# Spreading mixture weights over the partitions: row-copying DMAs instead of a selector matmul

**Trace summary.** How to read it: one execution, slowest core, us unless ns; L and a number is a source line. 1 busy time by engine, 2 the same in 40 slices (tenths; PEclk the granted TensorE clock), 3 DMA queues, 4 the chain that set the end, 5 groups by cost and what they waited for, 6 DMA issues and landing times.

```text
span 681.9 us, 13447 instructions
## 1 busy us (share of the span) xinstructions
PE 600.5 (88%) x4105; PEld 537.6 (79%) x4105; DVE 495.8 (73%) x1490; ACT 466.5 (68%) x1450; POOL 387.0 (57%) x758
## 2 busy tenths in 40 slices
PE   0778999999999999999999865899999885199995
PEld 0567889999989999999999755587878675199995
DVE  5899999999999999999999976754554676200111
ACT  5798999999999999999999973532222462122221
POOL 2589988888878878887777616800100134712222
PEclk9989999999999999999999996999999998589998
DMA  8852000000000000000004206550000570481000
GB/s 306 315 82 44 1 1 2 1 2 2 1 1 2 1 1 2 2 1 1 1 2 170 103 0 255 170 180 1 1 0 1 209 316 32 127 232 59 17 18 16
DMA packets 17480, 45.74 MB, mean 67 GB/s; under 512 B 2519, under 2 KB 11299, under 8 KB 14977
## 3 DMA queue, kind: packets, MB, share of 16 engines
q1 hardware_dynamic: 15296, 39.63, 16.5%
q0 software_dynamic: 2112, 5.25, 3.3%
HBM read 40.13 MB, written 7.10 MB: 69 GB/s over the span
## 4 chain that ended last, share of the span: by engine, by line
PE 45%; DVE 28%; POOL 16%; issue 6%; ACT 3%; DMA 1%; POOLq 0%; DVEq 0%; SPq 0%; ACTq 0%
PE PS L1370 8%; PE PS L1520 6%; DVE heads L857 5%; PE PS L1388 5%; PE PS L1531 5%; DVE st L850 5%; POOL sm L434 5%; PE PS L1243 4%; PE PS L1246 3%; PE PS L1270 3%; DVE nmax L844 2%; PE PS L1284 2%; PE PS L1262 2%; PE PS L1293 2%; DVE prob L863 1%
## 5 line engine op out<-in xcount | busy, mean ns | idle before, releaser
L434 POOL TENSOR_TENSOR sm<-sm,consts 128x6 f32<-128x6 f32 (+3 forms) x76 | 119.9, 1577 | 6.0
L422 POOL TENSOR_TENSOR sm<-st 128x6 f32<-128x6 f32 (+3 forms) x76 | 19.1, 251 | 171.9 <-DVE st L1080 92.4
L1243 PE MATMUL PS<-WL,XQ 128*128 128x256 f32 x384 | 100.8, 298 | 10.8 <-DVE WL L835 8.5
L561 ACT ACTIVATE prob<-PS,nmax 128x128 f32<-128x128 f32 x256 | 96.6, 468 | 7.8 <-DVE nmax L844 7.5
L1243 PE MATMUL PS<-WH,XQ 128*128 128x256 f32 x384 | 95.5, 284 | 0.0
L857 DVE TENSOR_SCALAR heads<-heads,sm 128x128 f32<-128x128 f32 x320 | 90.4, 351 | 1.2 <-POOL sm L434 1.0
L1243 PEld LDWEIGHTS PS<-WL,XQ 128*128 128x128 f32 x384 | 73.8, 192 | 12.7 <-issue 8.8
L850 DVE BATCH_NORM_STATS2 st<-heads 128x6 f32<-128x128 f32 x384 | 80.2, 277 | 3.8 <-ACT heads L549 2.7
L595 ACT ACTIVATE CAT<-PS,rsm 128x128 bf16<-128x128 f32 x256 | 79.0, 473 | 3.4 <-PE PS L1284 3.0
L1243 PEld LDWEIGHTS PS<-WH,XQ 128*128 128x128 f32 x384 | 74.1, 193 | 0.0
L561 ACT ACTIVATION_READ_ACCUMULATOR prob<-PS,nmax 128x1 f32 x256 | 72.9, 308 | 0.0
(11 more groups left out here) (195 smaller groups left out, 1564.9 us busy)
## 6 DMA issues: line engine op xcount, KB each, us to landing
WI<-wiwo SPq DMA_DIRECT2D x8, 1024.0 KB, 9.0
WO<-wiwo SPq DMA_DIRECT2D x8, 1024.0 KB, 10.9
wraw<-wqkv SPq DMA_DIRECT2D x7, 768.0 KB, 9.7
W<-w SPq DMA_DIRECT2D x3, 1408.0 KB, 8.1
WX<-wkvx SPq DMA_DIRECT2D x8, 256.0 KB, 10.2
WP<-wproj POOLq DMA_DIRECT2D x4, 512.0 KB, 5.3
ein<-zeros SPq DMA_DIRECT2D x16, 80.6 KB, 1.9
eres<-zeros SPq DMA_DIRECT2D x16, 80.0 KB, 1.9
```

Source lines behind the costliest of these rows:

```text
L434: tt(rows(8, 1), rows(9, 1), const(0, 1), ALU.pow).then_inc(hrstd, 1)
L561: last = nc.scalar.activation(prob[:, g % 2, j], pS[:, j], ACT.Exp, bias=nmax[:, g % 2, j:j + 1], accum_out=psum_[:, g % 2, j:j + 1])
L1243: mm(pP[:, at // 512, at % 512:at % 512 + 256], XQ[:, b % 2, t, k], W[:, g, k, at:at + 256], start=(k == 0 and W is WL), stop=(k == KD - 1 ...
```

**Starting point.**

- time, median of 3 runs: 686.32 us (684.98 to 687.38)
- profiled execution: 683.75 us, its span 681.9 us
- TensorE matmul busy, whole span: 600.5 us (88%)
- VectorE / ScalarE / GpSimd busy: 495.8 (73%) / 466.5 (68%) / 387.0 (57%)
- mean granted TensorE clock: 0.964
- 410 to 425 us, just ahead of the layer: TensorE busy, granted clock: 8.31 of 15 us, 0.63
- 440 to 530 us, the layer: TensorE busy in each 10 us: 10.00
- 470 to 480 us: VectorE / ScalarE busy: 4.52 / 2.46 of 10 us
- share of the DMA engines, 440 to 450 / 450 to 460 / 460 to 530 us: 0.53 / 0.60 / 0.00 to 0.01

**Reference program.**

```python
scores = jnp.einsum('btd,ed->bte', x, Wg)
topk_s, topk_i = jax.lax.top_k(scores, 2)
probs = jax.nn.softmax(topk_s, axis=-1)
onehot = (topk_i[..., None] == jnp.arange(E)).astype(x.dtype)
w = jnp.einsum('btk,btke->bte', probs, onehot)
for e in range(E):
    h = jax.nn.silu(x @ W1[e].T) * (x @ W2[e].T)
    y = y + w[..., e:e + 1] * (h @ W3[e].T)
```

**Change tried.** The selector, its input and its matmuls go, and the weights are no longer split in high and low parts. They are transposed as before, copied from PSUM to WTE (8 x 1,024), and stored to a DRAM buffer. For each step one or two DMAs (one for each expert that has rows in the tile) read an expert's row of 512 values and write it to every partition of that expert in one of four SBUF buffers (WT), from which VectorE's product reads it. Buffer v % 4 is loaded for step v once the product of step v - 4 is done. The stores of zeros move behind the loads of step 4 in SyncE's order, the third expert's weights behind those of step 12. ScalarE no longer waits for SEL.

```diff
+        def row_segments(j):
+            cuts = sorted({P * j, P * j + P} | {H0 * e for e in range(E0) if P * j < H0 * e < P * j + P})
+            return [(a // H0, a - P * j, b - P * j) for a, b in zip(cuts, cuts[1:])]
+
+        def weights_landed(v):
+            return 16 * sum(len(row_segments(w % NJ)) for w in range(v % WT_BUFS, v + 1, WT_BUFS))
...
-            sp.wait_ge(Z["zeroed"], 1)
-            for e in range(E1):
-                for h in range(2):
-                    at = CAP * e + HALF * h
-                    sp.dma_start(ein[at:at + HALF], zeros[0:HALF, :]).then_inc(ein_zero, 16)
-                    sp.dma_start(eres[at:at + HALF], zeros[0:HALF, 0:DM]).then_inc(ein_zero, 16)
-            sp.wait_ge(Z["w12h"], NJ)
-            sp.wait_ge(Z["w12l"], NJ)
-            expert_weights(3)
+            sp.wait_ge(Z["w_te"], 1)
+            sp.dma_start(wrow, WTE[:, :]).then_inc(Z["w_row"], 16)
+            sp.wait_ge(Z["w_row"], 16)
+            for v in range(NBLK * NJ):
+                blk, j = divmod(v, NJ)
+                wait(sp, Z["hh_raw"], v - WT_BUFS + 1)
+                for e, p0, p1 in row_segments(j):
+                    sp.dma_start(WT[p0:p1, v % WT_BUFS], wrow[e:e + 1, TB * blk:TB * blk + TB].broadcast_to([p1 - p0, TB]))\
+                        .then_inc(wt_in[v % WT_BUFS], 16)
+                if v == 4:
+                    sp.wait_ge(Z["zeroed"], 1)
+                    (the 32 stores of zeros, as above)
+                if v == NJ + 1:
+                    sp.wait_ge(Z["w12h"], NJ)
+                    sp.wait_ge(Z["w12l"], NJ)
+                    expert_weights(3)
...
-            act.wait_ge(Z["sel_done"], 1)
...
-            tt(w8[:, :, :], oh8[:, 0], oh8[:, 1], ALU.add).then_inc(*step_of("w_done"))
-            dve.wait_ge(*after("w_done"))
-            nc.vector.tensor_copy(w8h[:, :, :], w8[:, :, :]).then_inc(*step_of("w_hi"))
-            dve.wait_ge(*after("w_hi"))
-            nc.vector.tensor_copy(w8p[:, :, 0], w8h[:, :, :].bitcast(F32))
-            tt(w8p[:, :, 1], w8[:, :, :], w8h[:, :, :].bitcast(F32), ALU.subtract).then_inc(Z["w_parts"], 1)
-            dve.wait_ge(Z["sel_in_s"], 16)
-            nc.vector.tensor_copy(SEL[:, :], selraw[:, :]).then_inc(Z["sel_done"], 1)
+            tt(w8[:, :, :], oh8[:, 0], oh8[:, 1], ALU.add).then_inc(Z["w_done"], 1)
...
-                last = nc.vector.tensor_copy(WTE[:, TB * h:TB * h + TB], PS[0:16, 5 + h])
+                last = nc.vector.tensor_copy(WTE[:, TB * h:TB * h + TB], PS[0:E0, 5 + h])
...
-                dve.wait_ge(Z["wt_done"], v + 1)
-                tt(tB[:, v % 2], tB[:, v % 2], PS[:, 4 + v % 2], ALU.mult).then_inc(Z["hh_raw"], 1)
+                dve.wait_ge(wt_in[v % WT_BUFS], weights_landed(v))
+                tt(tB[:, v % 2], tB[:, v % 2], WT[:, v % WT_BUFS], ALU.mult).then_inc(Z["hh_raw"], 1)
...
-            def weights(v, blk, j):
-                if v >= 2:
-                    pe.wait_ge(Z["hh_raw"], v - 1)
-                mm(PS[:, 4 + v % 2], SEL[:, P * j:P * j + P], WTE[:, TB * blk:TB * blk + TB], start=True, stop=True)\
-                    .then_inc(Z["wt_done"], 1)
...
             inputs(2, 0, 2)
             pe.wait_ge(Z["w_te"], 1)
-            pe.wait_ge(Z["sel_done"], 1)
-            for v in range(2):
-                weights(v, 0, v)
...
-                if v + 2 < NBLK * NJ:
-                    weights(v + 2, (v + 2) // NJ, (v + 2) % NJ)
```

More of the change, by code:

```diff
@@ L39, with flamingo @@
 ROW = DM + 2
+WT_BUFS = 4
 TABLE_COLS = dict(mask=3 * P, iota_e=E1, tri=P, token=NB)
 NTABLE = sum(TABLE_COLS.values())
-def flamingo(nc, x_in, ctxT_in, params_in, wqkv_in, wkvx_in, wproj_in, ident_in, w12_in, w3_in, wg_in, sel_in,
+def flamingo(nc, x_in, ctxT_in, params_in, wqkv_in, wkvx_in, wproj_in, ident_in, w12_in, w3_in, wg_in,
              table_in, ctx_in, wqkv1_in, gw_in, wiwo_in, out):
@@ L186, in flamingo @@
         w8 = over("w8", [P, NB, 8])
-        w8p = over("w8p", [P, NB, 2, 8])
-        w8h = over("w8h", [P, NB, 8], F32R)
         tri = over("tri", [P, P], BF16)
@@ L197, in flamingo @@
         NTL = place("NTL", [P, KD, NB * P], F32R, at=slot_rest + 4 * KD * NB * P)
-        WTE = over("WTE", [16, NB * P], F32R)
-        SEL = over("SEL", [16, HID], F32R)
-        selraw_at = at
+        WTE = over("WTE", [E0, NB * P])
+        WT = over("WT", [P, WT_BUFS, TB])
         sA = over("sA", [P, 2, TB])
@@ L207, in flamingo @@
         assert at <= nc.sbuf_usable_end, at
-        selraw = place("selraw", [16, HID], F32, at=selraw_at)
         CTX = place("CTX", [P, NB, DM], F32, at=ctx_at)
@@ L235, in flamingo @@
         ein = nc.dram_tensor("ein", [E1 * CAP, ROW], F32, kind="Internal").ap()
+        wrow = nc.dram_tensor("wrow", [E0, NB * P], F32, kind="Internal").ap()
         eres = nc.dram_tensor("eres", [E1 * CAP, DM], F32, kind="Internal").ap()
@@ L267, in flamingo @@
         LATER = NB
-        names = """ident_in_s w12_in_s w3_in_s wg_in_s sel_in_s table_in_s ctx1_in_s wqkv1_in_s gw_in_s w12h w12l n_T
-            nt_raw nt_hi nt_lo scores_done gap_done gap_exp w_parts w_T w_te sel_done w3h w3l hh_raw hh_hi wt_done ab_done silu_done tb_done
+        names = """ident_in_s w12_in_s w3_in_s wg_in_s table_in_s ctx1_in_s wqkv1_in_s gw_in_s w12h w12l n_T
+            nt_raw nt_hi nt_lo scores_done gap_done gap_exp w_done w_T w_te w_row w3h w3l hh_raw hh_hi ab_done silu_done tb_done
             hh_done y_done x2_done qkv_done val_done qk_ev v_ev s1_done masked nmax1 exp1 rinv1 pn1 t1_done evt1
@@ L275, in flamingo @@
         wiwo_in_s = wx_in
+        wt_in = [sem(f"wt_in{i}") for i in range(WT_BUFS)]
         fo_out = [sem(f"fo_out{r}") for r in range(2)]
@@ L370, in _ @@
             sp.wait_ge(res_done, NB)
-            sp.dma_start(selraw[:, :], sel_in).then_inc(Z["sel_in_s"], 16)
             sp.dma_start(WQ1[:, :, :], wqkv1_in).then_inc(Z["wqkv1_in_s"], 16)
@@ L375, in _ @@
             expert_weights(2)
-            sp.wait_ge(Z["zeroed"], 1)
-            for e in range(E1):
-                for h in range(2):
-                    at = CAP * e + HALF * h
-                    sp.dma_start(ein[at:at + HALF], zeros[0:HALF, :]).then_inc(ein_zero, 16)
-                    sp.dma_start(eres[at:at + HALF], zeros[0:HALF, 0:DM]).then_inc(ein_zero, 16)
-            sp.wait_ge(Z["w12h"], NJ)
-            sp.wait_ge(Z["w12l"], NJ)
-            expert_weights(3)
+            sp.wait_ge(Z["w_te"], 1)
[9 more added lines that the diff above has]
+                    sp.wait_ge(Z["zeroed"], 1)
+                    for e in range(E1):
+                        for h in range(2):
+                            at = CAP * e + HALF * h
+                            sp.dma_start(ein[at:at + HALF], zeros[0:HALF, :]).then_inc(ein_zero, 16)
+                            sp.dma_start(eres[at:at + HALF], zeros[0:HALF, 0:DM]).then_inc(ein_zero, 16)
+                if v == NJ + 1:
+                    sp.wait_ge(Z["w12h"], NJ)
+                    sp.wait_ge(Z["w12l"], NJ)
+                    expert_weights(3)
             sp.wait_ge(Z["y_done"], NBLK * NJ)
@@ L1404, in _ @@
                 inputs(v, 0, v)
-            pe.wait_ge(Z["w_parts"], 1)
+            pe.wait_ge(Z["w_done"], 1)
             for i in range(NB):
-                last = nc.tensor.transpose(PS[0:16, 5 + i // 4, P * (i % 4):P * (i % 4) + P],
-                                           w8p[:, i].rearrange("p a e -> p (a e)"), ident[:, :])
+                last = nc.tensor.transpose(PS[0:E0, 5 + i // 4, P * (i % 4):P * (i % 4) + P], w8[:, i], ident[:, :])
             last.then_inc(Z["w_T"], 1)
@@ L1607 @@
                              p <= q, p + P * np.arange(NB)[None, :]], axis=1).astype(np.float32)
-    expert_of = (np.arange(HID)[None, :] // H0 == np.arange(16)[:, None] % E0).astype(np.float32)
     wi, wo = a["L1_ffn_wi"], a["L1_ffn_wo"]
@@ L1614 @@
         "wg": a["L0_ffn_Wg"].reshape(E0, KD, P).transpose(2, 1, 0),
-        "sel": expert_of, "table": tables, "ctx": a["ctx_2048"],
+        "table": tables, "ctx": a["ctx_2048"],
         "wqkv1": np.stack([a[f"L1_xattn_W{n}"].T for n in "QKV"], axis=1),
```

**Forecast.** TensorE was taken as the dense layer's limit. 12.4 us saved, less 0.8 at the start and 4 of stall, is 7.6, plus perhaps 0.5: 678.2 us. Range: no stall (674) to a stall with some clock loss.

**After the run.** Faster: a run takes 1.2% less time than it did.

The changed kernel took 677.54 us (676.02 to 679.01) beside 685.65 us for the kernel before (684.07 to 687.38): ratio 0.9881, 95% interval 0.9847 to 0.9915. So it is 6 to 8 us faster; the two intervals overlap, so that the difference between the two comparisons is not clear of noise.

The account below looks back on a forecast made before the run.

Parts of the forecast that it names:

- The price of one selector matmul: In each dense-layer step, the selector matmul costs TensorE about 0.6 us: 0.97 us with it, 0.35 without.
- All 20 of them: The 20 selector matmuls inside the loop, about 0.6 us each, take 12.4 us in all off TensorE's path.
- The start: Start of the dense layer: WTE ready perhaps 2.5 us earlier, yet the first mixing matmul about 0.8 us later.
- Store and load: Before the first product: a DRAM write of about 2 us, then a 256 KB load of about 3 us.
- TensorE's stall before step 5: Step 5's load waits behind 17 us of zero-store issues on SyncE, idling TensorE about 4 us, once.
- The strongest way to a slower kernel: TensorE's new gaps (3 to 4 us each) drop its clock to 0.5, costing about 13 us: 691 us; chance of slower 0.07.
- What follows the layer just shifts: Work behind the dense layer only moves in time; no saving or cost was put on it.
- the third expert's weights, moved behind step 12: Later loads have four steps of 4.2 us of lead, and moving these weights doesn't break that.

**Why the prediction was right, and where its steps were not.**

The kernel became 6 to 8 us faster because TensorE, which is the limit of the dense layer, no longer runs a 16-row matmul in each step. With such matmuls put back into the changed kernel, unread, it took 690.1 us instead of 677.5, and the stretch from the mixing of step 5 to the last was 70.95 us, to the hundredth that of the kernel before, instead of 62.85: 8.1 us in one stretch. Fourteen of them lie in it, worth 0.63 us each by the distance of steps (4.81 against 4.18 us), which makes 8.8. The other 0.7 us came back as longer steps of the changed kernel in three places: 4.29 us behind the stall of step 5, 4.58 where the second block of tokens begins, and 3.82 instead of 3.66 for the last.

Point by point:

- The price of one selector matmul was read as about 0.6 us, from the distance between its neighbours and not from its own duration. It is 0.63 us. Right, and the most important term.
- All 20 of them were counted, 12.4 us. That is a little too much even where nothing else stands in the way: with the store to DRAM and the wait for the load left out (and with them the true mixture weights) and the stores of zeros spread over eight steps, TensorE had neither a stall of more than 0.4 us nor a clock loss, and first to last mixing was 81.56 us instead of 92.22, 10.7 less for 19 such matmuls, which at 0.63 us make 12.0. In the kernel as changed, the five between the first mixing and step 5 gave nothing: that stretch is 21.86 us against 21.27 before, since there the chain of store, load and SyncE's 32 stores of zeros sets the pace.
- The start, that is the first mixing matmul, was forecast 0.8 us later. Counted from SyncE's first issue once the first attention is done it came 28.51 us behind it (28.65 in a second trace) against 27.74 before: 0.8 to 0.9 us later. The sum is right though its parts were off against each other. Store and load took 1.8 and 4.0 us where about 2 and 3 had been put, and WTE, the transposed weights, was ready 4 us earlier, not 2.5; counted from that issue it was 3.2 us. Where the loads need not wait for WTE and its store, the first mixing comes 4.1 us earlier than in the changed kernel.
- TensorE's stall before step 5, whose load stands behind the stores of zeros, was forecast at 4 us, with the load landing near 461 and TensorE wanting it at 459. The load landed at 461.0, but the stall was 1.2 us (2.2 in a second trace). This is the term that was mis-sized. What was missing from it stood in another sentence, as the way to a slower kernel: the gap before the first mixing did bring the clock to 0.5, so that steps 0 and 1 took 2.3 us more (1.7 in the second trace) and TensorE came to step 5 later. The prediction set the clock loss against the sum as a cost of its own and gave it a small chance, where it happened and disappeared in the stall behind it: loss and stall together are 3.5 and 3.9 us in the two traces. With the gap filled by unread matmuls the stall was 3.24 us, near the 4 that had been worked out without clock loss.
- The strongest way to a slower kernel was that each of two new gaps leaves TensorE at half speed for some 13 us. That did not come: after the first gap the clock was back 5.0 us after work began, and the second gap of 1.2 us did not bring it down.
- What follows the layer just shifts: 148.1 us from the last mixing to the end, 148.3 before. Right, within a scatter of 1.6 us (149.7 in a second trace of the changed kernel); so is that the third expert's weights, moved behind step 12, make no product wait.

The total of 678.2 us came within a microsecond of both measurements, 677.54 and 677.45, and that is in part luck. The saving, forecast at 8.1 us, was 8.1 by one comparison and 6.4 by the other: the kernel before took 685.65 and 683.85 us there, less than the 686.32 from which the forecast subtracts. In the sum two wrong terms (a clock loss of 2.3 us left out, a stall about 2 to 3 us too long) stand for the same time: both are ways to read one moment, the landing of step 5's load. That moment was forecast to the microsecond, though its parts were not: WTE earlier than forecast by 1.5 us, the first load longer by 1.0.

**What to carry to other kernels.**

Where an operand moves from a matmul to a DMA, ask for two moments before adding up costs: when the first load lands, and when the first load lands that stands behind other work in the same issuing queue. In this kernel what TensorE saved before the later of them was lost (five selector matmuls fewer from the first mixing to that of step 5, and yet 21.86 us instead of 21.27), and 2.3 us of clock loss there cost nothing in the end. The two losses hid each other, so that spreading the stores of zeros gave 1.2 us, filling TensorE's gap with unread matmuls cost 1.9, and both together gave 3.1. Filling the early gap alone did harm because the later one grew to 3.24 us and brought the clock down where no wait stood behind it. Here the later wait was the one to remove first.

**What the runs showed of the hardware that was not expected.**

- A 512-column matmul of 16 rows between matmuls of 128 rows costs 0.63 us, both when it read the selector and WTE and when it read slices of two other tiles. One of 128 rows costs 0.23: 17 unread ones, put in to fill a gap, stood 0.226 us apart (438.28 to 441.9). Around the 16-row one the weight loads lose their overlap. In the kernel before the load for the projection at 476.31 starts at 476.08, with the matmul ahead of it, but the loads for the selector's matmul (476.62) and for the first mixing matmul (477.05) start together with their own matmuls:
```profile
476.08 0.19 PEld L1370 LDWEIGHTS PS<-NTH,W12H 128*128 128x128 f32 x1
476.62 0.18 PEld L1379 LDWEIGHTS PS<-WTE,SEL 16*128 16x128 f32 x1 [0.35 <-issue]
477.05 0.19 PEld L1388 LDWEIGHTS PS<-W3L,HHH 128*128 128x128 f32 x1 [0.24 <-issue]
```
  The Trainium skill (TensorEngine Tiling (Array Packing); Tiling Modes, Key Properties) says that a change of tiling mode, not just of tile, drains the engine. The two idle times (0.35 and 0.24 us) would fit that, but no run here shows which mode the 16-row matmul is in, so why it costs more stays open. A selector padded to 128 rows was not tried.
- Gaps of TensorE of 3.2 us (before step 5, in the kernel with the first gap filled) and of 3.7 to 4.2 us (before the first mixing, in four traces) brought the granted clock to 0.5; those of 1.2 and 2.2 us before step 5 did not. After it fell, full clock came back 3.3 us after work began in the first case and 4.4 to 8.8 us in the four others (8.8 with the 16-row matmuls put back); in one of these four, the second trace of the changed kernel, it had fallen only 0.9 us after TensorE began again. What sets the differences stays open.
- 36 loads, each of which reads one 2 KB row and writes it to up to 128 partitions, landed in a median of 3.2 us (1.7 to 6.4). With the 32 stores of zeros spread over eight steps, four behind each step's loads, no product but the first waited for its load.
